# The first layer's bias and exponential unit on the transposed features, and four key gathers in flight

**Profiler page.** The page is one execution under the profiler, slowest core; times in us unless marked ns, Lnnn a source line. Parts: engine busy times, 40 slices in busy tenths (PEclk is TensorE's granted clock), DMA queues, the critical chain, the costliest instruction groups (busy, mean ns, idle before and its releaser), DMA issues.

```text
span 1747.2 us, 27255 instructions
## 1 busy us (share of the span) xinstructions
PE 1544.5 (88%) x6490; PEld 901.4 (52%) x6494; DVE 998.5 (57%) x2491; ACT 183.2 (10%) x360; POOL 1054.2 (60%) x1190
## 2 busy tenths in 40 slices
PE   3787969999987997999879988876899999899997
PEld 1343635555547554666545544443555556455553
DVE  8899653454540888888867776551443543222332
ACT  0210111111110111011100011112011111000000
POOL 2682546665535778887167655432677775377674
PEclk9897989999995999889989999886699999899999
DMA  6322049887740113111178866552113113489897
GB/s 229 120 98 82 37 167 338 285 264 241 233 133 3 46 48 101 30 38 38 37 254 277 268 224 208 181 158 70 20 47 110 47 38 56 163 305 299 286 301 268
DMA packets 86645, 268.61 MB, mean 154 GB/s; under 512 B 31867, under 2 KB 32242, under 8 KB 86582
## 3 DMA queue, kind: packets, MB, share of 16 engines
q0 software_dynamic: 51840, 199.49, 37.1%
q1 hardware_dynamic: 34742, 68.32, 10.9%
HBM read 236.18 MB, written 31.57 MB: 153 GB/s over the span
## 4 chain that ended last, share of the span: by engine, by line
PE 61%; POOL 15%; issue 8%; DMA 7%; DVE 7%; ACT 1%; DVEq 1%; SPq 0%; POOLq 0%; PEldq 0%; ACTq 0%
PE ps L1121 14%; PE ps L1161 11%; PE ps L1092 11%; POOL ring L438 10%; PE ps L1163 6%; PE ps L1164 5%; PE ps L1007 3%; PE ps L1034 3%; DMA ring<-rows,idxr 2%; PE ps L1037 2%; DVE stage L666 2%; PE ps L1050 2%; POOL ring L411 2%; DMA ring<-rows,idx 1%; DMA ring<-rows,idxs 1%
## 5 line engine op out<-in xcount | busy, mean ns | idle before, releaser
L1121 PE MATMUL ps<-wreg,hT 128*128 128x384 f32 x1440 | 486.4, 500 | 7.5 <-PEq L1114 6.6
L438 POOL DMA_INDIRECT ring<-keys,idxr x360 | 383.9, 1066 | 167.0 <-issue 110.2
L411 POOL DMA_INDIRECT ring<-rows,idxr x304 | 300.1, 987 | 218.9 <-PE ps L1161 82.6
L1121 PEld LDWEIGHTS ps<-wreg,hT 128*128 128x128 f32 x1440 | 280.5, 196 | 202.2 <-issue 22.8
L1161 PE MATMUL ps<-ring,zw 128*128 x664 | 240.4, 523 | 26.6 <-DVE zw L911 26.5
L1092 PE MATMUL ps<-ring,zw 128*128 x664 | 235.1, 499 | 18.8 <-DVE zw L744 18.7
L841 DVE TENSOR_TENSOR hn<-hn,al 128x1024 f32 (+1 forms) x166 | 137.5, 828 | 119.5 <-POOL al L449 79.3
L411 POOL DMA_INDIRECT ring<-rows,idx x152 | 146.1, 961 | 96.2 <-PE ps L1092 82.1
L1161 PEld LDWEIGHTS ps<-ring,zw 128*128 128x128 f32 x664 | 133.3, 204 | 131.7 <-issue 69.0
L909 DVE TENSOR_TENSOR ring<-ring,al x166 | 159.3, 960 | 42.8 <-SPq L328 24.8
L1092 PEld LDWEIGHTS ps<-ring,zw 128*128 128x128 f32 x664 | 114.3, 191 | 93.7 <-issue 49.6
(11 more groups left out here) (175 smaller groups left out, 1340.5 us busy)
## 6 DMA issues: line engine op xcount, KB each, us to landing
wreg<-in_L_gnn_W SPq DMA_DIRECT2D x12, 2304.0 KB, 10.6
rows<-stage SPq DMA_DIRECT2D x30, 386.0 KB, 2.6
rows<-stage SPq DMA_DIRECT2D x30, 384.5 KB, 3.0
ring<-keys,idxr POOLq DMA_INDIRECT x360, 2.6
ring<-rows,idxr POOLq DMA_INDIRECT x304, 4.6
rows<-wreg SPq DMA_DIRECT2D x10, 384.0 KB, 3.1
xs<-in_x SPq DMA_DIRECT2D x3, 1152.0 KB, 10.3
out_x<-xs SPq DMA_DIRECT2D x9, 384.0 KB
```

The costliest lines, as they stand in the source:

```text
L411: nc.gpsimd.indirect_dma_start(ring[:, t % (2 * RING), 0:WIDTH[l]], None, rows[l], bass.IndirectOffsetOnAxis(idx[:, t:t + 1], 0)).then_inc ...
L438: nc.gpsimd.indirect_dma_start(kb[:, n % KSEMS, t % KB, 0:4], None, keys[l], bass.IndirectOffsetOnAxis(idxr[:, t:t + 1], 0)).then_inc(k_in ...
L1121: last = mm(ps[:, 2 * (nt % 2) + h, 0:HALF], hT[:, k, nt * P:(nt + 1) * P], wreg[:, r % 2, k, h * HALF:(h + 1) * HALF], start=(k == 0), st ...
```

**Starting point.**

| what | value |
|---|---|
| time, median of 3 runs | 1744.78 us (1741.37 to 1746.79) |
| the profiled execution's own time | 1749.11 us |
| its span | 1747.2 us |
| TensorE busy | 1544.5 us (88%) |
| VectorE busy | 998.5 us (57%) |
| GpSimd busy | 1054.2 us (60%) |
| ScalarE busy | 183.2 us (10%) |
| mean granted clock | 0.912 |

**Task.**

```python
def rgat_conv(x, W, q, k, b, src, dst, etype, heads, out_ch, n_nodes):
    xr = jnp.einsum('nd,rdf->rnf', x, W)
    oi = xr[etype, dst]
    oj = xr[etype, src]
    alpha = jax.nn.leaky_relu(oi @ q + oj @ k, 0.2)
    m = jax.ops.segment_max(alpha, dst, num_segments=n_nodes)
    e = jnp.exp(alpha - m[dst])
    z = jax.ops.segment_sum(e, dst, num_segments=n_nodes)
    a = e / (z[dst] + 1e-16)
    msg = (a[:, :, None] * oj.reshape(-1, heads, out_ch)).reshape(-1, heads * out_ch)
    return jax.ops.segment_sum(msg, dst, num_segments=n_nodes) + b

h = jnp.maximum(_layernorm(x), 0.0)
x = x + graph_conv(h, edge_index, W0, b0)
h = jnp.maximum(_layernorm(x), 0.0)
h = jax.nn.elu(rgat_conv(h, W1, q1, k1, b1, src, dst, edge_type, 4, 192, n))
x = x + rgat_conv(h, W2, q2, k2, b2, src, dst, edge_type, 1, 768, n)
```

**Modification.** The bias of the first relational layer is loaded as one column per block of 128 features (b1c), since after the transposition a feature is a partition. ScalarE reads the transposed tile from PSUM twice in six blocks each: once negated with a negated bias through Relu into etmp, once with the bias through Relu into hT, and then makes the exponential over etmp. VectorE adds exp - 1 to hT. The bias addition (L884) and the ELU on hn are gone. The transposes of tile j - 2 follow the row products of tile j (before: of tile j - 3). The query product waits for the finished hT (h2_ready). The second bias is loaded earlier, to the buffer that the first one used. Of the key gathers, four at most are outstanding, each on one of four semaphores.

```diff
+KFLIGHT = 4
...
+                sp.dma_start(b1c[:, 0, :], bd[1].rearrange("(k p) -> p k", p=P)).then_inc(s_b1, 16)
...
                     for t in range(n * KB, (n + 1) * KB):
-                        nc.gpsimd.indirect_dma_start(kb[:, n % KSEMS, t % KB, 0:4], None, keys[l], bass.IndirectOffsetOnAxis(idxr[:, t:t + 1], 0)).then_inc(k_in[l][n % KSEMS], 16)
+                        if t >= KFLIGHT:
+                            pool.wait_ge(k_in[l][t % KFLIGHT], 16 * (t // KFLIGHT))
+                        nc.gpsimd.indirect_dma_start(kb[:, n % KSEMS, t % KB, 0:4], None, keys[l], bass.IndirectOffsetOnAxis(idxr[:, t:t + 1], 0)).then_inc(k_in[l][t % KFLIGHT], 16)
...
-                    pool.wait_ge(k_in[l][n % KSEMS], 16 * KB * (n // KSEMS + 1))
+                    for s in range(KFLIGHT):
+                        pool.wait_ge(k_in[l][s], 16 * KB // KFLIGHT * (n + 1))
+                    pool.sem_inc(turn, 1)
...
+                    act.wait_ge(s_b1, 16)
+                    nc.scalar.activation(b1c[:, 1, :], b1c[:, 0, :], ACT.Copy, scale=-1.0).then_inc(b1_neg, 1)
+                    act.wait_ge(b1_neg, 1)
...
-                        copy_t(NW + 2 * NT + nt, hT[:, :, nt * P:(nt + 1) * P]).then_inc(t_free, 1)
+                        n = NW + 2 * NT + nt
+                        act.wait_ge(t_ready, n + 1)
+                        if nt >= 1:
+                            act.wait_ge(h2_ready, nt)
+                        for k in range(KT):
+                            last = nc.scalar.activation(etmp[:, k * P:(k + 1) * P], tbuf(n)[:, k * P:(k + 1) * P], ACT.Relu, bias=b1c[:, 1, k:k + 1], scale=-1.0)
+                        last.then_inc(elu_neg, 1)
+                        for k in range(KT):
+                            last = nc.scalar.activation(hT[:, k, nt * P:(nt + 1) * P], tbuf(n)[:, k * P:(k + 1) * P], ACT.Relu, bias=b1c[:, 0, k:k + 1])
+                        last.then_inc(t_free, 1)
+                        act.wait_ge(elu_neg, nt + 1)
+                        nc.scalar.activation(etmp[:, :], etmp[:, :], ACT.Exp, scale=-1.0).then_inc(elu_exp, 1)
...
-                        act.wait_ge(elu_in, j + 1)
                         if j >= 1:
-                            act.wait_ge(hn_ready, 2 * NT + j)
-                        nc.scalar.activation(etmp[:, :], hn[:, j % 2, :], ACT.Relu, scale=-1.0).then_inc(elu_neg, 1)
-                        act.wait_ge(elu_neg, j + 1)
-                        nc.scalar.activation(etmp[:, :], etmp[:, :], ACT.Exp, scale=-1.0).then_inc(elu_exp, 1)
-                        if j >= 2:
-                            node_tile(j - 2)
-                    for j in (NT - 2, NT - 1):
-                        node_tile(j)
+                            node_tile(j - 1)
+                    node_tile(NT - 1)
...
                     dve.wait_ge(w_used[l], 2 * bnd[j + 1] + 2 * RING)
+                    if l == 1 and j >= 1:
+                        dve.wait_ge(divided, j)
...
-                def add_bias(j):
-
-                    if j == 0:
-                        dve.wait_ge(s_bias[1], 16)
-                    dve.wait_ge(divided, j + 1)
-                    V.tensor_tensor(hn[:, j % 2, :], hn[:, j % 2, :], bias[:, :], ALU.add).then_inc(elu_in, 1)
-                    dve.wait_ge(elu_in, j + 1)
-
                 def elu(j):
 
                     dve.wait_ge(elu_exp, j + 1)
-                    V.scalar_tensor_tensor(hn[:, j % 2, :], etmp[:, :], -1.0, hn[:, j % 2, :], ALU.add, ALU.max).then_inc(hn_ready, 1)
+                    dve.wait_ge(t_free, NW + 2 * NT + j + 1)
+                    h2 = hT[:, :, j * P:(j + 1) * P]
+                    V.scalar_tensor_tensor(h2, etmp[:, :].rearrange("p (k c) -> p k c", k=KT), -1.0, h2, ALU.add, ALU.add).then_inc(h2_ready, 1)
...
-                            if j >= 2:
-                                elu(j - 2)
-                            add_bias(j - 1)
+                            if j >= 3:
+                                elu(j - 3)
...
-                pe.wait_ge(t_free, NW + l * NT + 2 * g + 2)
+                if l == 1:
+                    pe.wait_ge(t_free, NW + NT + 2 * g + 2)
+                else:
+                    pe.wait_ge(h2_ready, 2 * g + 2)
...
+                if l == 2 and nt % 2 == 1 and nt >= 3:
+                    by_node(l, nt // 2 - 1)
+                if l == 1:
+                    pe.wait_ge(hn_ready, NT + nt + 1)
+                    pe.wait_ge(t_free, n)
+                else:
+                    pe.wait_ge(divided, nt + 1)
+                    pe.wait_ge(t_free, n - 1)
...
-                if l == 2 and nt % 2 == 0 and nt >= 2:
-                    by_node(l, nt // 2 - 1)
...
-                    if l == 1 and j >= 3:
-
-                        for nt in ([j - 3] if j < NT else [j - 3, j - 2, j - 1]):
+                    if l == 1 and j >= 2:
+
+                        for nt in ([j - 2] if j < NT else [j - 2, j - 1]):
                             to_features(2, nt)
```

More of the change, by code:

```diff
@@ L43 @@
 KSEMS = 3
+KFLIGHT = 4
+assert KB % KFLIGHT == 0
 assert KBATCHES * KB == 2 * NPAIR
@@ L178, in gnn_kernel @@
         stats = sb("stats", [P, 2, 6])
+        b1c = sb("b1c", [P, 2, KT])
         mv = sb("mv", [P, NT, 2])
@@ L247, in gnn_kernel @@
         qs_ready = sem("qs_ready")
-        k_in = {l: [sem(f"k_in{l}_{i}") for i in range(KSEMS)] for l in (1, 2)}
+        k_in = {l: [sem(f"k_in{l}_{i}") for i in range(KFLIGHT)] for l in (1, 2)}
         k_sum = {l: sem(f"k_sum{l}") for l in (1, 2)}
@@ L260, in gnn_kernel @@
         rz_ready, divided = sem("rz_ready"), sem("divided")
-        elu_in, elu_neg, elu_exp = sem("elu_in"), sem("elu_neg"), sem("elu_exp")
+        elu_neg, elu_exp, h2_ready = sem("elu_neg"), sem("elu_exp"), sem("h2_ready")
+        s_b1, b1_neg = sem("s_b1"), sem("b1_neg")
         rows_go = {l: sem(f"rows_go{l}") for l in (1, 2)}
@@ L293, in _ @@
                     sp.dma_start(qk1[:, :, a, :], v.rearrange("(t p) h -> p t h", p=P)).then_inc(s_qk, 16)
+            with nc.allow_non_contiguous_dma(reason="a small vector"):
+                sp.dma_start(b1c[:, 0, :], bd[1].rearrange("(k p) -> p k", p=P)).then_inc(s_b1, 16)
             def prepare_load(l, r, buf):
@@ L338, in _ @@
             sp.wait_ge(x1_ready, NT)
-            sp.dma_start(bias[:, :], bd[1].partition_broadcast(P)).then_inc(s_bias[1], 16)
+            sp.dma_start(bias[:, :], bd[2].partition_broadcast(P)).then_inc(s_bias[2], 16)
             for l in (1, 2):
@@ L363, in _ @@
                     load_weights(2, 1)
-                    sp.wait_ge(hn_ready, 3 * NT)
-                    sp.dma_start(bias[:, :], bd[2].partition_broadcast(P)).then_inc(s_bias[2], 16)
             for j in range(NT):
@@ L924, in _ @@
                 if l == 1:
+                    elu(NT - 2)
                     elu(NT - 1)
@@ L1067, in to_features @@
                         by_node(l, nt // 2 - 1)
-                pe.wait_ge(hn_ready, l * NT + nt + 1)
-                pe.wait_ge(t_free, n if l == 1 else n - 1)
+                if l == 2 and nt % 2 == 1 and nt >= 3:
[6 more added lines that the diff above has]
+                    pe.wait_ge(t_free, n - 1)
                 for k in range(KT):
```

**Effect.** Faster: a run takes 2.3% less time than it did.

The kernel after takes 1703.95 us (median, 1701.78 to 1706.11), the kernel before, timed again beside it, 1745.78 us: 41.8 us less, ratio 0.9768 with a 95% interval from 0.9751 to 0.9784.

What follows compares the result with a forecast made beforehand. TensorE was taken to set the pace in the first relational layer's aggregation, stalling at tile boundaries. 1744.8 - 25 (stalls) + 0 (tail) + 2 (key gathers) = about 1722 us, range 1708 to 1738.

Steps and rivals of the forecast that it cites:

- The idle time: First relational layer's aggregation: TensorE's stalls at tile boundaries, 27.7 us (33.9 idle against 6.2 in the second layer); 25 saved.
- The step that failed: First layer's aggregation: TensorE's 254.6 busy of 288.5 us; only the idle 33.9 us was compared and counted for gain.
- The bias addition and VectorE's wait: First layer's tile boundaries: VectorE's waits for the division, 24.8 us, go, and so do its bias additions of 0.96 us each.
- The tail: Work after the last row product up to the next stage, 27.9 us: chain keeps its length, 0 give or take 4.
- The key gathers: Key phase of the first layer, paced by GpSimd: new wait mostly met, five more instructions per batch of twelve cost about 2 us.
- The feared 0.15 us for every wait: Adverse case: every key gather pays 0.15 us for its wait, over 180 gathers of a layer; slower overall had 0.06.
- The 1752 us: Adverse case's total: the key gathers' waits plus a chain 10 us longer a tile pair erase the gain; slower overall had 0.06.

**Why the prediction was right in its direction and wrong in its size.**

**The main cause.** In the first relational layer's aggregation TensorE stood idle at eight of nine tile boundaries, and behind seven of them it ran row products at a lowered clock. From the fourth boundary on, the division of a finished tile waited for transposes that stand behind the current tile's row products, because the divided tile had only two buffers. Behind the division stood three things that TensorE waited for: the next accumulator (6.2 us in the aggregation), VectorE's bias addition and row scaling (14.5 us), and ScalarE's copy of the query product, which came after the exponential unit (9.0 us). The change makes the division wait for transposes made one boundary earlier, and takes the bias, the unit and that copy out of the line behind it. The aggregation fell from 288.5 to 242.1 us, 46.4 of the 47.3 us by which the two profiled spans differ: 28.7 us of idle time, and 17.7 us of busy time, through the clock. With the bias addition and the exponential unit left as they were, and only a third buffer, the order on ScalarE and the place of the scores' transposes changed, the kernel took 1705.5 us, 39.3 us less, beside 41.8 us for the change. With the division's wait alone put back in the kernel after, it took 1719.6 us, 25.2 us less. So putting the wait back costs about 16 us, and clearing what had stood behind it gains 25.2 us even with the wait in place. The two routes overlap, as either brought the clock of the aggregation back (0.98 and 0.99). How the 39.3 us divide between the division's wait and the place of the scores' transposes stays open: no run tried them apart.

**The idle time: right.** The prediction compared the 33.9 us that TensorE sat idle in the first layer's aggregation with the 6.2 us of the second layer's, which does the same row products, and counted 25 of the 27.7 us as saved. It fell to 5.2 us, 28.7 us saved. The Trainium skill, page "Perfetto Trace Analysis", section "Optimization Strategy", says that the same gap repeated on the engine that should be full can mean too few buffers for the next tile. The kernel with a third buffer agrees: 35.3 us less in the aggregation, though the order on ScalarE was changed with it, and the change itself got there with two buffers.

**The step that failed: busy time was taken as fixed.** The prediction's sum took TensorE's 254.6 busy us for the work to be done and only counted idle time as gain. The work took 236.9 us after. The mean row matmul went from 523 to 492 ns, since after a stall they had run at 1.2 GHz: one stretch of 5.4 us after a boundary had a granted clock of 0.61 and 12 records, the 7.0 us after it 1.00 and 23. With zeros multiplied inside the stalls and all waits kept, the kernel took 1727.4 us, 17.4 us less, and the row products 223.1 us instead of 240.4. That is the missing term; the forecast of 23 us plus 17.4 gives 40.4, beside the 41.8 measured. The clock of 0.92 beside 0.98 for the second layer was in the very rows that the prediction quoted, and it read only their busy column. The Trainium skill, page "TensorE: Matmul & The Clock Gate", section "Why this matters for your kernels", says that long enough pauses between bursts of matmuls bring the clock down to half; the stretch at 0.61, behind a pause of 4.51 us, agrees. In this kernel waits of 1.55 and 2.33 us close together also lowered it, to 0.84 over the next tile.

**The bias addition and VectorE's wait: right, but not the whole chain.** The prediction named the 24.8 us that VectorE waited for the division, and its additions of 0.96 us, and said that both would go. They did: after the change VectorE waits for no division there. At six boundaries TensorE had waited for VectorE's next row, 14.5 of its 33.9 idle us; the division itself and the copy of the query product held it for the other 15.2 us at boundaries. With the additions still in place, a third buffer and the order changed, the aggregation took 253.2 us and 10.7 us of such waits remained at the boundaries; with the change it took 242.1. The difference of 11.1 us is what the bias and the unit on the old path were still worth once the division came early, as far as two kernels that also differ in their buffers can show it.

**The tail: right within its bounds.** Zero, give or take 4 us, was counted for what follows the last row product, and it went from 27.9 to 29.1 us. Twelve activations of 128 columns took 3.0 us (from 1127.13 to the exponential at 1130.15; the estimate was 3.5). That the chain kept its length held only because two things offset each other. The old unit with a third buffer and the new order has a tail of 22.2 us, 6.9 us less than the change, in which the query product waits for the whole unit of a tile (5.03 and 9.04 us of idle TensorE). This takes back most of the 11.1 us, and the two kernels ended together, at 1703.95 and 1705.5 us, with ranges that overlap.

**The key gathers: too small to see.** 2 us of cost were counted, with no row behind the figure; the edit alone measured 1745.98 us beside 1744.86, a ratio of 1.0003 (0.999 to 1.0016), which neither confirms nor excludes them. It had no visible part in the outcome. The feared 0.15 us for every wait did not come: 25 waits of 9.6 us in all, and the issue time 7 us lower. The 1752 us that the prediction gave for that case do not follow from its terms: 0.15 us for each of 180 gathers is 27 us a layer, and one layer of that and one step of 10 us on the chain already bring 1722 us to 1759. The earlier load of the second bias was not tried alone; all that follows the tail changed by 1 us.

**What to carry to other kernels.**

When a stall of TensorE goes, count its idle time and then ask what its busy time was made of: read the granted clock of the same window beside a window that does the same work without stalls, and add the difference of the two busy times of the same matmuls. List the waits of the stalled engine itself by what released them: here three releasers shared one late operation. To find that operation, follow one boundary in the timeline for what starts too late (here the division) and ask which buffer or which place in an engine's order holds it; another buffer and a changed order may do most of what a larger rearrangement does. Multiplying zeros inside the stalls separates the price of the clock from that of the wait.

**What was not expected of the hardware.**

The clock fell after stalls shorter than 5 us with small work among them. In the kernel before, TensorE waited 4.51 us, or 1.55 us and then 2.3 to 2.7 us with two small multiplications between them, and the row products up to the next boundary had granted clocks from 0.79 to 0.87. This is the stretch behind a boundary without a single wait above 2.33 us (the columns are busy times of TensorE, its weight loads, VectorE, ScalarE and GpSimd, then the clock):

```profile
1112.90:1128.60 15.70, 15.68 (x41) 8.78 (x42) 11.06 (x21) 0.53 (x1) 7.89 (x9) 0.84 0.51 154
```

Behind the two boundaries with one wait of 2.34 and 2.38 us the clock was 0.93 and 1.00. With waits of 1.55 us alone, one at a boundary, it stayed at 0.99. Multiplications of zeros in bf16 were enough to keep it at 0.99.

Work added to a kernel made it 1% faster: 264 multiplications that nobody needs, in stalls that stayed where they were, took 17.4 us off.
